# Gated cross-attention and a mixture of eight experts on one core: every expert item runs 512 columns through one straight body

## The chip, the cores and the metric

The kernel runs on one core of one Trainium2 chip. The metric is the device time of an execution in microseconds (us). The kernel before takes 1480.2 us (median of three runs, 1478.54 to 1481.13).

The core's engines each have a sequencer of their own, which works through a program of its own and waits on semaphores: PE (TensorE, the matrix unit), DVE (VectorE), ACT (ScalarE), POOL (GpSimd) and SP (which only issues DMAs here). A profile shows the sequencers' own instructions (branches, register loads) with a q behind the name: PEldq, ACTq, DVEq, POOLq.

## The reference

The input x has 8 x 112 = 896 tokens of 512 numbers. Cut to what matters:

```
x = x + tanh(g_xattn) * cross_attention(layernorm(x), ctx)        # 16 heads
t = layernorm(x)
probs = softmax(t @ router_w)                                      # 8 experts
gates = the 4 largest of a token, divided by their sum
h1 = silu(t @ w1[e]);  h2 = silu(h1 @ w2[e]);  o[e] = h2 @ w3[e]   # 512->1024->1024->512
x = x + tanh(g_ffn) * sum over e of gates[:, e] * o[e]
```

All is float32. The kernel computes only the four chosen experts of each token.

## The kernel before, in words

`program` builds two parts, one behind the other: `build_attention` (to about 600 us) and `build_experts`, which alone is changed. A product of two float32 matrices is made by `three_pass` (lines 30 to 34) from three matmuls on rounded high parts and low parts: high x high, high x low, low x high. So a value that feeds a matmul is written twice, as `..._hi` by ACT and as `..._lo` by DVE.

Routing (lines 994 to 1042) gives each expert the list of its tokens. A list holds at most CAP = 512 of them; an expert with more gets a further item. There are at least 8 items, and in this run 8, one for each expert. The number of items is read from memory by every engine (`items_count`, line 831), since it is known only on the chip, and every engine then runs a loop on a register, `Fori(0, items)`: SP at line 869, POOL at 903, ACT at 954, DVE at 1118 and PE at 1206. The engines meet through semaphores whose targets are computed from the loop register w.

An item of the loop is this:

- The gathered tokens lie transposed in `xT_hi` and `xT_lo` (4 blocks of 128 partitions x 512 columns, a column for each place in the list).
- Layer 1: for m from 0 to 7, PE accumulates 4 k-blocks x 3 passes = 12 matmuls into `bank_h[m % 3]`. ACT applies Silu twice, to `h_full` and to `h_hi` (lines 961, 962), and DVE subtracts for `h_lo` (line 1122). PE waits at m >= 3 for h_lo of m - 3, since the bank is used again.
- Layer 2: for m from 8 to 15 the same with 8 k-blocks, 24 matmuls each.
- Layer 3: for four weight units u, for each block i of 128 tokens, 2 x 3 matmuls of 512 columns into `bank_y[i]`. Here the tokens are the stationary side, so their number sets the number of blocks.
- ACT scales the four blocks of y by the gate into `y_sb` (line 978), and POOL adds the rows to the output with four indirect DMAs (line 908). When these have landed it increments `y_free` (line 911); DVE waits for that at m = 4 of the next item before it copies `idx` and `gate` (lines 1127 to 1130).
- Beside it the weights of later units are loaded by SP and split into high and low by ACT and DVE (`unit`), and the next item's list is made: DVE writes a one-hot matrix for each of 8 batches (`hot`, line 1052), PE multiplies it with the table of rows (`lists_of`, line 1181, behind m = 2 to 9), DVE makes indices of it, POOL gathers the rows (line 899) and PE transposes them (`turn`, line 1191).

The width. A list mostly has fewer than 512 tokens. Routing therefore writes `width_no`, for each item the smallest of the widths 384, 416, 448, 480 and 512 that holds its list, as a number from 0 to 4 (lines 1109 to 1113). `by_width` (line 836) is called by ACT, DVE and PE at the top of each item: it loads the number into a register of the sequencer (line 838) and chooses with a chain of `If ... Else` (line 844) among five copies of the item's body, `layers(width)`, which lie one behind the other in the program. The copy for 512 comes first, the one for 384 last. With fewer than 512 columns the moving side of layers 1 and 2 is narrower, and with 384 layer 3 has three blocks. The gather, the lists and the scatter are of 512 rows for any width. From the shapes in the trace, the eight items have the widths 512, 480, 448, 448, 384, 512, 448, 480.

The order of the work inside a body is written out by hand through the points m and u at which things are placed (`TURN_H`, `TURN_W`, `LAG`).

Of the kernel before, what the change touches and what calls it, by code (L numbers as in the profile page):

```python
# [14 lines left out]
P = 128  # L15
# [655 lines left out]
WIDTHS = tuple(range(CAP - P, CAP + 1, 32))  # L671
# [12 lines left out]
def build_experts(nc, io, out, keep):  # L684

    acc, ident, ffn_gate = keep["acc"], keep["ident"], keep["ffn_gate"]
    assert B * S <= CAP + WIDTHS[0]
    with ExitStack() as ctx:
        def sb(name, shape, dt=F32):
            return ctx.enter_context(nc.sbuf_tensor(name, shape, dt))  # L690
# [22 lines left out]
        width_no = sb("width_no", [1, NIT], mybir.dt.int32)  # L713
# [10 lines left out]
        def rb(name, shape, dt=F32):  # L724
            return routing.enter_context(nc.sbuf_tensor(name, shape, dt))
# [34 lines left out]
        width_f = rb("width_f", [1, E])  # L760
# [74 lines left out]

        def by_width(eng, w, layers):

            no = eng.value_load(width_no[0:1, bass.ds(w, 1)], min_val=0, max_val=len(WIDTHS) - 1)

            def choose(at):  # L840
                if at == 0:
                    layers(WIDTHS[0])
                    return
                with eng.If(no > at - 1):
                    layers(WIDTHS[at])
                with eng.Else():
                    choose(at - 1)

            choose(len(WIDTHS) - 1)

# [63 lines left out]
        def _(act):  # L914
# [39 lines left out]
            with act.Fori(0, items) as w:  # L954
                def layers(width):
                    for m in range(2 * FK):
                        n = 2 * FK * w + m
                        act.wait_ge(h_done, n + 1)
                        if m >= 2:
                            act.wait_ge(h_ready, n - 1)  # L960
                        nc.scalar.activation(h_full[:, m % 2, 0:width], bank_h[m % 3][:, 0:width], ACT.Silu)  # L961
                        nc.scalar.activation(h_hi[m // FK][:, m % FK, 0:width], bank_h[m % 3][:, 0:width], ACT.Silu).then_inc(h_hi_ready, 1)  # L962
                        if m >= FK or m % 2:
                            unit(w, AHEAD + unit_of(m))
                        if m in TURN_H:
                            turned(w + 1, TURN_H.index(m))
                    for u in range(NU - 4, NU):
                        unit(w, AHEAD + u)
                        if u in TURN_W:
                            turned(w + 1, len(TURN_H) + TURN_W.index(u))  # L970
                    act.wait_ge(cur_ready, w + 1)
                    blocks = -(-width // P)
                    for i in range(blocks):
                        act.wait_ge(y_done, BLK * w + i + 1 + BLK)
                        if i == 0:
                            act.wait_ge(y_free, w + 1)
                        rows = min(P, width - i * P)
                        nc.scalar.activation(y_sb[0:rows, i, :], bank_y[i][0:rows, :], ACT.Copy,  # L978
                                             scale=gate[0:rows, i:i + 1]).then_inc(y_ready, 1 if i < blocks - 1 else BLK - i)

                by_width(act, w, layers)

        @block.vector
        def _(dve):
# [122 lines left out]
            v.tensor_tensor(row_tab[:, E:2 * E, :, 3], gate_ovf[:], row_tab[:, E:2 * E, :, 2].bitcast(F32), ALU.subtract)  # L1107

            v.tensor_scalar(width_no[:, E:NIT], count[0:1, :], 0.0, None, ALU.mult)
            then(v.tensor_scalar(width_f[:], count[0:1, :], float(WIDTHS[0]), None, ALU.is_gt))  # L1110
            for width in WIDTHS[1:-1]:
                then(v.scalar_tensor_tensor(out=width_f[:], in0=count[0:1, :], scalar=float(width), in1=width_f[:], op0=ALU.is_gt, op1=ALU.add))
            v.tensor_copy(width_no[:, 0:E], width_f[:]).then_inc(tables_ready, 1)
# [4 lines left out]
            with dve.Fori(0, items) as w:  # L1118
                def layers(width):
                    for m in range(2 * FK):  # L1120
                        dve.wait_ge(h_hi_ready, 2 * FK * w + m + 1)
                        v.tensor_tensor(h_lo[m // FK][:, m % FK, 0:width], h_full[:, m % 2, 0:width], h_hi[m // FK][:, m % FK, 0:width].bitcast(F32),  # L1122
                                        ALU.subtract).then_inc(h_ready, 1)
                        if m >= FK or m % 2:
                            unit(w, AHEAD + unit_of(m))
                        if m == FK // 2:
                            dve.wait_ge(y_free, w + 1)
                            dve.wait_ge(list_step, 4 * w + 4)
                            v.tensor_copy(idx[:], idx_next[:])
                            v.tensor_copy(gate[:], gate_next[:]).then_inc(cur_ready, 1)  # L1130
                        if m < B:
                            hot(w + 1, m)
                        if m == B + LAG:
                            dve.wait_ge(cur_ready, w + 1)
                            make_list(w + 1)
                        if m in TURN_H:
                            turned(w + 1, TURN_H.index(m))
                    for u in range(NU - 4, NU):
                        unit(w, AHEAD + u)
                        if u in TURN_W:  # L1140
                            turned(w + 1, len(TURN_H) + TURN_W.index(u))

                by_width(dve, w, layers)

        @block.tensor
        def _(pe):
# [59 lines left out]
            with pe.Fori(0, items) as w:  # L1206
                pe.wait_ge(xT_ready, BLK * w + BLK)
                def layers(width):
                    for m in range(2 * FK):
                        layer2 = m >= FK  # L1210
                        n = 2 * FK * w + m
                        u = unit_of(m)
                        pe.wait_ge(unit_lo, NU * w + u + 1)
                        if m >= 3:
                            pe.wait_ge(h_ready, n - 2)
                        kk = FK if layer2 else DK
                        for k in range(kk):
                            if m == FK:
                                pe.wait_ge(h_ready, 2 * FK * w + k + 1)
                            at = slice(k * P, k * P + P) if layer2 else slice(k * 2 * P + (m % 2) * P, k * 2 * P + (m % 2) * P + P)  # L1220
                            src_hi = h_hi[0][:, k, 0:width] if layer2 else xT_hi[:, k, 0:width]
                            src_lo = h_lo[0][:, k, 0:width] if layer2 else xT_lo[:, k, 0:width]
                            last = three_pass(mm, bank_h[m % 3][:, 0:width], w_hi[:, u % RING, at], w_lo[:, u % RING, at], src_hi, src_lo,
                                              k == 0, k == kk - 1)
                        last.then_inc(h_done, 1)
                        if LAG <= m < B + LAG:
                            lists_of(w + 1, m - LAG)
                        if m in TURN_H:
                            turn(w + 1, TURN_H.index(m))
                    blocks = -(-width // P)  # L1230
                    for u in range(12, NU):
                        pe.wait_ge(unit_lo, NU * w + u + 1)
                        for i in range(blocks):
                            for c in range(2):
                                k = 2 * (u - 12) + c
                                if i == 0:
                                    pe.wait_ge(h_ready, 2 * FK * w + FK + k + 1)
                                at = slice(c * D, (c + 1) * D)
                                tok = slice(i * P, min((i + 1) * P, width))
                                last = three_pass(mm, bank_y[i][0:min(P, width - i * P), :], h_hi[1][:, k, tok], h_lo[1][:, k, tok], w_hi[:, u % RING, at], w_lo[:, u % RING, at],  # L1240
                                                  k == 0, k == FK - 1)
                            if u == NU - 1:
                                last.then_inc(y_done, 1 if i < blocks - 1 else BLK - i)
                        if u < NU - 1:
                            last.then_inc(unit_used, 1)
                        if u in TURN_W:
                            turn(w + 1, len(TURN_H) + TURN_W.index(u))

                by_width(pe, w, layers)

# [76 lines left out]
```

## Time and profile before

| what | value |
|---|---|
| median of three runs | 1480.2 us |
| the profiled execution: its span, first to last instruction | 1475.4 us |
| what the median has over the span | 4.8 us |
| PE busy | 1281.9 us, 87% |
| DVE, ACT, POOL busy | 710.8, 649.2, 377.5 us |
| PE idle for "issue" before the first matmul of layer 1 | 70.3 us |
| mean granted TensorE clock | 0.934 of full |
| weight loads | 132 of 512 KB |

The page gives one time for the profiled execution, that of its span. Busy times are shares of the whole span, attention included; what the change touches lies behind 640 us. "issue" is time in which an engine waited for nothing that the profile shows as a releaser: its sequencer had not yet come to the instruction. Durations of matmuls overlap: the array takes the next one before the last has ended. So 0.40 us of duration may stand for a step of 0.23.

### The profile page before, as it was taken

The numbers are of one execution on the slowest core, as the hardware profiler recorded it, in microseconds if no ns is written. First come the engines' busy times: TensorE is split into PE (matmuls) and PEld (weight loads), VectorE is DVE, ScalarE is ACT, GpSimd is POOL, SyncE is SP. The second block draws the span as 40 slices with busy tenths as digits, with TensorE's granted clock in tenths as the row PEclk, the third lists the DMA queues.
The fourth block names the chain that finished last, engine by engine and source line by source line (L and its number), as shares of the span: only waits on it lengthen the run. The fifth ranks groups of instructions, "written<-read, shape, count | busy, mean of one in ns | idle before, by whom it ended". The sixth has DMA issues, their size and how long they took to land.

```text
span 1475.4 us, 19444 instructions
## 1 busy us (share of the span) xinstructions
PE 1281.9 (87%) x6060; PEld 1056.9 (72%) x6061; DVE 710.8 (48%) x1280; ACT 649.2 (44%) x1246; POOL 377.5 (26%) x356
## 2 busy tenths in 40 slices
PE   1698999999899989759989979879669999796994
PEld 1566876787587758638878869669469788695883
DVE  4777647756774776454324424333224433342441
ACT  2566556646665665224334333333234433332441
POOL 2655345426543644210110011101101110111011
PEclk9699999999999999759999989989879999898997
DMA  6120011002000000532442434434414533344242
GB/s 163 43 58 1 1 52 50 0 1 75 25 0 27 25 0 0 185 125 72 128 104 94 136 76 129 111 66 133 116 46 143 131 114 115 74 130 117 73 123 36
DMA packets 47373, 114.33 MB, mean 77 GB/s; under 512 B 6063, under 2 KB 15953, under 8 KB 47169
## 3 DMA queue, kind: packets, MB, share of 16 engines
q1 hardware_dynamic: 39681, 94.23, 20.5%
q0 software_dynamic: 7488, 17.83, 6.5%
q8 instruction: 73, 1.20, 0.4%
q14 instruction: 131, 1.07, 0.3%
HBM read 97.88 MB, written 14.16 MB: 76 GB/s over the span
## 4 chain that ended last, share of the span: by engine, by line
PE 49%; issue 7%; DVE 1%; POOL 1%; DMA 1%; ACTq 0%; ACT 0%; SPq 0%; DVEq 0%; POOLq 0%
PE bank_h L32 12%; PE bank_h L33 11%; PE bank_h L34 11%; PE bank_y L34 4%; PE bank_y L33 4%; PE bank_y L32 4%; PE bank_t L1181 2%; PE bank_t L1191 1%; PE bank_t L1151 1%; PE bank_h L1158 0%; POOL out_x L908 0%; DMA iota<-in_iota 0%; DMA xg<-xn_rows,idx_next 0%; PE bank_t L1198 0%; POOL xg L899 0%
## 5 line engine op out<-in xcount | busy, mean ns | idle before, releaser
L1122 DVE TENSOR_TENSOR h_lo<-h_full,h_hi 128x448 fp32r<-128x448 f32 (+3 forms) x128 | 82.2, 642 | 422.6 <-ACT h_hi L962 422.5
L961 ACT ACTIVATE h_full<-bank_h 128x448 f32<-128x448 f32 (+3 forms) x128 | 71.6, 559 | 308.1 <-PE bank_h L34 308.0
L32 PE MATMUL bank_h<-h_hi,w_hi 128*128 128x448 f32 (+3 forms) x512 | 193.2, 377 | 0.0
L33 PE MATMUL bank_h<-h_lo,w_hi 128*128 128x448 f32 (+3 forms) x512 | 190.5, 372 | 0.0
L34 PE MATMUL bank_h<-h_hi,w_lo 128*128 128x448 f32 (+3 forms) x512 | 190.4, 372 | 0.0
L1047 DVE TENSOR_TENSOR w_lo<-raw,w_hi 128x1024 fp32r<-128x1024 f32 x128 | 156.1, 1225 | 33.4 <-ACT w_hi L935 33.4
L32 PE MATMUL bank_h<-xT_hi,w_hi 128*128 128x448 f32 (+3 forms) x256 | 106.4, 416 | 70.3 <-issue 70.3
L899 POOL DMA_INDIRECT xg<-xn_rows,idx_next x36 | 38.4, 1065 | 417.4 <-DVE idx_next L1071 409.1
L935 ACT ACTIVATE w_hi<-raw 128x1024 fp32r<-128x1024 f32 x132 | 139.3, 1061 | 0.0
L250 POOL TENSOR_TENSOR turned<-turned,sin_q 128x448 f32<-128x448 f32 x96 | 120.1, 1267 | 71.2 <-ACT turned L331 71.2
L257 POOL TENSOR_TENSOR probs<-probs,rinv 112x375 f32<-112x375 f32 x128 | 103.5, 811 | 133.0 <-DVE rinv L439 133.0
L908 POOL DMA_INDIRECT out_x<-y_sb,idx x32 | 50.5, 1579 | 328.2 <-ACT y_sb L978 320.9
L303 ACT ACTIVATE probs<-bank_b,nmax 112x375 f32<-112x375 f32 x128 | 73.5, 575 | 83.9 <-DVE nmax L433 82.1
L32 PEld LDWEIGHTS bank_h<-xT_hi,w_hi 128*128 128x128 f32 x256 | 52.8, 206 | 79.7 <-issue 73.9
L34 PEld LDWEIGHTS bank_h<-h_hi,w_lo 128*128 128x128 f32 x512 | 96.2, 188 | 12.2
L32 PEld LDWEIGHTS bank_h<-h_hi,w_hi 128*128 128x128 f32 x512 | 96.3, 188 | 11.5
L33 PEld LDWEIGHTS bank_h<-h_lo,w_hi 128*128 128x128 f32 x512 | 96.2, 188 | 11.5
L33 PE MATMUL bank_h<-xT_lo,w_hi 128*128 128x448 f32 (+3 forms) x256 | 101.3, 396 | 0.0
L34 PE MATMUL bank_h<-xT_hi,w_lo 128*128 128x448 f32 (+3 forms) x256 | 100.8, 394 | 0.0
L32 PE MATMUL bank_y<-w_hi,h_hi 128*128 128x512 f32 x248 | 99.5, 401 | 0.0
L34 PE MATMUL bank_y<-w_hi,h_lo 128*128 128x512 f32 x248 | 98.4, 397 | 0.0
L33 PE MATMUL bank_y<-w_lo,h_hi 128*128 128x512 f32 x248 | 97.8, 395 | 0.0
(211 smaller groups left out, 2693.8 us busy)
## 6 DMA issues: line engine op xcount, KB each, us to landing
raw<-in_units SPq DMA_DIRECT2D x132, 512.0 KB, 3.5
wq_raw<-in_wq SPq DMA_DIRECT2D x16, 256.0 KB, 2.7
wo<-in_wo SPq DMA_DIRECT2D x16, 256.0 KB, 2.7
wc_raw<-in_wc SPq DMA_DIRECT2D x16, 192.0 KB, 2.7
acc<-in_x SPq DMA_DIRECT2D x4, 448.0 KB, 6.0
out_x<-acc SPq DMA_DIRECT2D x1, 1792.0 KB, 12.4
xn_rows<-xn SPq DMA_DIRECT2D x1, 1792.0 KB, 15.7
wqr<-in_wqr SPq DMA_DIRECT2D x16, 96.0 KB, 2.9
```

The source lines that it names most:

```text
L32: mm(out, lhs_hi, rhs_hi, start=first, stop=False)
L33: mm(out, lhs_hi, rhs_lo, start=False, stop=False)
L34: return mm(out, lhs_lo, rhs_hi, start=False, stop=last)
L250: pool.tensor_tensor(v, v, sin_q[:, i:i + 1, :].to_broadcast([P, B // 2, S]), ALU.mult).then_inc(sine_ready, 1)
L257: pool.tensor_tensor(probs[:, hh, :], probs[:, hh, :], rinv[:, hh:hh + 1].to_broadcast([S, L]), ALU.mult).then_inc(prob_ready, 1)
L303: nc.scalar.activation(probs[:, hh, :], score_bank(b, hh)[0:S, 0:L], ACT.Exp, bias=nmax[:, hh:hh + 1], accum_out=rowsum[:, hh:hh + 1]).the ...
L899: pool.indirect_dma_start(xg[:, i, :], None, xn_rows, bass.IndirectOffsetOnAxis(ap=idx_next[:, i:i + 1], axis=0)).then_inc(gathered[i], 16)
L908: pool.indirect_dma_start(sum_rows, bass.IndirectOffsetOnAxis(ap=idx[:, i:i + 1], axis=0), y_sb[:, i, :], None, compute_op=ALU.add).then_i ...
L935: nc.scalar.activation(w_hi[:, u % RING, :], raw[:, u % RAW, :], ACT.Copy).then_inc(unit_hi, 1)
L961: nc.scalar.activation(h_full[:, m % 2, 0:width], bank_h[m % 3][:, 0:width], ACT.Silu)
L1047: v.tensor_tensor(w_lo[:, u % RING, :], raw[:, u % RAW, :], w_hi[:, u % RING, :].bitcast(F32), ALU.subtract).then_inc(unit_lo, 1)
L1122: v.tensor_tensor(h_lo[m // FK][:, m % FK, 0:width], h_full[:, m % 2, 0:width], h_hi[m // FK][:, m % FK, 0:width].bitcast(F32), ALU.subtra ...
```

## The change

`width_no`, `width_f`, `WIDTHS`, the instructions that fill them and `by_width` leave the program. ACT, DVE and PE have one body each, that for 512 columns and four blocks, straight in the loop. The semaphore that told that the tables are ready is incremented by an instruction of its own.

```diff
-        def by_width(eng, w, layers):
-
-            no = eng.value_load(width_no[0:1, bass.ds(w, 1)], min_val=0, max_val=len(WIDTHS) - 1)
-
-            def choose(at):
-                if at == 0:
-                    layers(WIDTHS[0])
-                    return
-                with eng.If(no > at - 1):
-                    layers(WIDTHS[at])
-                with eng.Else():
-                    choose(at - 1)
-
-            choose(len(WIDTHS) - 1)
...
             with act.Fori(0, items) as w:
-                def layers(width):
-                    for m in range(2 * FK):
...
-                        nc.scalar.activation(h_full[:, m % 2, 0:width], bank_h[m % 3][:, 0:width], ACT.Silu)
...
-                by_width(act, w, layers)
+                for m in range(2 * FK):
...
+                    nc.scalar.activation(h_full[:, m % 2, :], bank_h[m % 3][:, :], ACT.Silu)
...
+                for i in range(BLK):
+                    act.wait_ge(y_done, BLK * w + i + 1 + BLK)
...
-            v.tensor_tensor(row_tab[:, E:2 * E, :, 3], gate_ovf[:], row_tab[:, E:2 * E, :, 2].bitcast(F32), ALU.subtract)
-
-            v.tensor_scalar(width_no[:, E:NIT], count[0:1, :], 0.0, None, ALU.mult)
-            then(v.tensor_scalar(width_f[:], count[0:1, :], float(WIDTHS[0]), None, ALU.is_gt))
-            for width in WIDTHS[1:-1]:
-                then(v.scalar_tensor_tensor(out=width_f[:], in0=count[0:1, :], scalar=float(width), in1=width_f[:], op0=ALU.is_gt, op1=ALU.add))
-            v.tensor_copy(width_no[:, 0:E], width_f[:]).then_inc(tables_ready, 1)
+            then(v.tensor_tensor(row_tab[:, E:2 * E, :, 3], gate_ovf[:], row_tab[:, E:2 * E, :, 2].bitcast(F32), ALU.subtract))
+
+            dve.sem_inc(tables_ready, 1)
...
             with pe.Fori(0, items) as w:
                 pe.wait_ge(xT_ready, BLK * w + BLK)
-                def layers(width):
...
-                            src_hi = h_hi[0][:, k, 0:width] if layer2 else xT_hi[:, k, 0:width]
...
-                        for i in range(blocks):
...
-                by_width(pe, w, layers)
+                for m in range(2 * FK):
...
+                        src_hi = h_hi[0][:, k, 0:CAP] if layer2 else xT_hi[:, k, 0:CAP]
...
+                    for i in range(BLK):
```

DVE's body (`h_lo`, line 1122) is changed in the same way. Waits, their order and the loops of SP and POOL stay as they are.

## Rows read from the trace of the kernel before

**Rows 1.** Items, boundaries between them, tail: busy time of the engines, by window.

```profile
core 0: us, PE busy (x) PEld busy (x) DVE busy (x) ACT busy (x) POOL busy (x), PEclk, DMA share, GB/s
658.05:755.24 97.19, 97.11 (x432) 78.65 (x432) 37.08 (x51) 37.39 (x57) 4.06 (x4) 0.98 0.34 108
755.24:768.86 13.62, 9.13 (x41) 7.71 (x41) 1.97 (x4) 5.21 (x9) 6.32 (x4) 0.96 0.62 82
853.50:864.07 10.57, 0.00 (x0) 0.00 (x1) 0.00 (x0) 0.68 (x1) 6.30 (x4) 0.64 0.71 90
...
864.07:870.00 5.93, 5.93 (x16) 5.28 (x17) 0.00 (x0) 1.86 (x3) 0.00 (x0) 0.50 0.23 41
...
952.91:968.87 15.96, 0.00 (x1) 0.01 (x1) 0.00 (x0) 1.09 (x2) 6.33 (x4) 0.58 0.55 75
...
1056.64:1082.94 26.30, 0.00 (x2) 0.01 (x1) 0.00 (x0) 1.97 (x2) 6.32 (x4) 0.59 0.37 49
...
1157.88:1159.14 1.26, 0.00 (x1) 0.00 (x1) 0.00 (x0) 0.69 (x1) 0.00 (x0) 1.00 0.10 33
1159.14:1254.59 95.45, 95.36 (x432) 77.30 (x432) 37.14 (x51) 38.12 (x57) 10.31 (x8) 1.00 0.40 111
1254.59:1272.30 17.71, 8.48 (x41) 7.69 (x41) 1.91 (x4) 5.11 (x9) 6.30 (x4) 0.82 0.48 64
...
1352.25:1363.73 11.48, 0.00 (x0) 0.01 (x1) 0.00 (x0) 0.68 (x1) 6.33 (x4) 0.61 0.71 91
...
1456.40:1475.40 19.00, 0.00 (x0) 0.00 (x0) 0.00 (x0) 0.68 (x1) 6.32 (x4) 0.61 0.44 56
```

**Rows 2.** Layer 2's matmuls from 750 us on, by width: busy us, mean ns.

```profile
L33 PE MATMUL bank_h<-h_lo,w_hi 128*128 128x448 f32 x192 | 69.8, 363 | 0.0
...
L33 PE MATMUL bank_h<-h_lo,w_hi 128*128 128x480 f32 x128 | 48.5, 379 | 0.0
...
L33 PE MATMUL bank_h<-h_lo,w_hi 128*128 128x512 f32 x64 | 25.4, 396 | 0.0
...
L33 PE MATMUL bank_h<-h_lo,w_hi 128*128 128x384 f32 x64 | 21.5, 336 | 0.0
```

**Rows 3.** PE's branches: duration ns (min/median/max), first and last start us.

```profile
L844 PEldq COMPARE_BRANCH  x26: 70/3524/5828, 657.8 to 1452.0; - x26
...
L1206 PEldq COMPARE_BRANCH  x8: 85/4510/5080, 754.3 to 1455.8; - x8
...
L1206 PEldq COMPARE_BRANCH  x1: 4352/4352/4352, 1153.6 to 1153.6; - x1
...
L520 PEldq COMPARE_BRANCH  x4: 76/210/242, 190.8 to 600.3; - x4
```

**Rows 4.** Chain of waits before item 0 and before item 5: start us, us.

```profile
650.64 3.81 DMA xg<-xn_rows,idx_next
...
656.99 1.06 issue
...
1157.88 1.26 issue
```

**Rows 5.** Sequencers' instructions and the table load at two boundaries, by line.

```profile
L954 ACTq COMPARE_BRANCH  x1: 50/50/50, 1158.1 to 1158.1; - x1
L954 ACTq FUSED_REGOPS  x1: 56/56/56, 1161.3 to 1161.3; - x1
...
1162.09 1.28 ACT L961 ACT_TABLE_LOAD   x1 [3.42 <-issue]
...
L954 ACTq COMPARE_BRANCH  x1: 55/55/55, 857.1 to 857.1; - x1
L954 ACTq FUSED_REGOPS  x1: 56/56/56, 862.0 to 862.0; - x1
...
L911 POOLq EVENT_SEMAPHORE  x1: 17/17/17, 1171.1 to 1171.1; - x1
...
L1128 DVEq ALU_OP  x1: 40/40/40, 1175.5 to 1175.5; - x1
```

More of the change, by code:

```diff
@@ L670 @@
 BLK = CAP // P
-WIDTHS = tuple(range(CAP - P, CAP + 1, 32))
 MAXOVF = TOPK * B * S // (CAP + 1)
@@ L686, in build_experts @@
     acc, ident, ffn_gate = keep["acc"], keep["ident"], keep["ffn_gate"]
-    assert B * S <= CAP + WIDTHS[0]
     with ExitStack() as ctx:
@@ L712, in build_experts @@
         experts = sb("experts", [1, NIT], mybir.dt.int32)
-        width_no = sb("width_no", [1, NIT], mybir.dt.int32)
         n_items = sb("n_items", [1, 1], mybir.dt.int32)
@@ L759, in build_experts @@
         items_f = rb("items_f", [P, NIT])
-        width_f = rb("width_f", [1, E])
         gate_ovf = rb("gate_ovf", [S, E, B])
@@ L954, in _ @@
             with act.Fori(0, items) as w:
-                def layers(width):
-                    for m in range(2 * FK):
[L957 to L960, printed above, removed]
-                        nc.scalar.activation(h_full[:, m % 2, 0:width], bank_h[m % 3][:, 0:width], ACT.Silu)
[L962 to L972, printed above, removed]
-                    for i in range(blocks):
[L974 to L979, printed above, removed]
@@ L981, in _ @@
-                by_width(act, w, layers)
+                for m in range(2 * FK):
+                    n = 2 * FK * w + m
+                    act.wait_ge(h_done, n + 1)
+                    if m >= 2:
+                        act.wait_ge(h_ready, n - 1)
+                    nc.scalar.activation(h_full[:, m % 2, :], bank_h[m % 3][:, :], ACT.Silu)
+                    nc.scalar.activation(h_hi[m // FK][:, m % FK, :], bank_h[m % 3][:, :], ACT.Silu).then_inc(h_hi_ready, 1)
+                    if m >= FK or m % 2:
+                        unit(w, AHEAD + unit_of(m))
+                    if m in TURN_H:
+                        turned(w + 1, TURN_H.index(m))
@@ new lines, in _ @@
+                for u in range(NU - 4, NU):
+                    unit(w, AHEAD + u)
+                    if u in TURN_W:
+                        turned(w + 1, len(TURN_H) + TURN_W.index(u))
+                act.wait_ge(cur_ready, w + 1)
+                for i in range(BLK):
+                    act.wait_ge(y_done, BLK * w + i + 1 + BLK)
+                    if i == 0:
+                        act.wait_ge(y_free, w + 1)
+                    nc.scalar.activation(y_sb[:, i, :], bank_y[i][:, :], ACT.Copy, scale=gate[:, i:i + 1]).then_inc(y_ready, 1)
@@ L1118, in _ @@
             with dve.Fori(0, items) as w:
-                def layers(width):
[L1120 to L1141, printed above, removed]
@@ L1143, in _ @@
-                by_width(dve, w, layers)
+                for m in range(2 * FK):
+                    dve.wait_ge(h_hi_ready, 2 * FK * w + m + 1)
+                    v.tensor_tensor(h_lo[m // FK][:, m % FK, 0:CAP], h_full[:, m % 2, 0:CAP], h_hi[m // FK][:, m % FK, 0:CAP].bitcast(F32),
+                                    ALU.subtract).then_inc(h_ready, 1)
+                    if m >= FK or m % 2:
+                        unit(w, AHEAD + unit_of(m))
+                    if m == FK // 2:
+                        dve.wait_ge(y_free, w + 1)
+                        dve.wait_ge(list_step, 4 * w + 4)
+                        v.tensor_copy(idx[:], idx_next[:])
+                        v.tensor_copy(gate[:], gate_next[:]).then_inc(cur_ready, 1)
+                    if m < B:
+                        hot(w + 1, m)
+                    if m == B + LAG:
+                        dve.wait_ge(cur_ready, w + 1)
+                        make_list(w + 1)
+                    if m in TURN_H:
+                        turned(w + 1, TURN_H.index(m))
@@ L1145, in _ @@
+                for u in range(NU - 4, NU):
+                    unit(w, AHEAD + u)
+                    if u in TURN_W:
+                        turned(w + 1, len(TURN_H) + TURN_W.index(u))
         @block.tensor
@@ L1207, in _ @@
                 pe.wait_ge(xT_ready, BLK * w + BLK)
[L1208 to L1220, printed above, removed]
-                            src_hi = h_hi[0][:, k, 0:width] if layer2 else xT_hi[:, k, 0:width]
[L1222 to L1247, printed above, removed]
@@ L1249, in _ @@
-                by_width(pe, w, layers)
+                for m in range(2 * FK):
+                    layer2 = m >= FK
+                    n = 2 * FK * w + m
+                    u = unit_of(m)
+                    pe.wait_ge(unit_lo, NU * w + u + 1)
+                    if m >= 3:
+                        pe.wait_ge(h_ready, n - 2)
+                    kk = FK if layer2 else DK
+                    for k in range(kk):
+                        if m == FK:
+                            pe.wait_ge(h_ready, 2 * FK * w + k + 1)
+                        at = slice(k * P, k * P + P) if layer2 else slice(k * 2 * P + (m % 2) * P, k * 2 * P + (m % 2) * P + P)
+                        src_hi = h_hi[0][:, k, 0:CAP] if layer2 else xT_hi[:, k, 0:CAP]
+                        src_lo = h_lo[0][:, k, 0:CAP] if layer2 else xT_lo[:, k, 0:CAP]
+                        last = three_pass(mm, bank_h[m % 3][:, 0:CAP], w_hi[:, u % RING, at], w_lo[:, u % RING, at], src_hi, src_lo,
+                                          k == 0, k == kk - 1)
+                    last.then_inc(h_done, 1)
+                    if LAG <= m < B + LAG:
+                        lists_of(w + 1, m - LAG)
+                    if m in TURN_H:
+                        turn(w + 1, TURN_H.index(m))
@@ new lines, in _ @@
+                for u in range(12, NU):
+                    pe.wait_ge(unit_lo, NU * w + u + 1)
+                    for i in range(BLK):
+                        for c in range(2):
+                            k = 2 * (u - 12) + c
+                            if i == 0:
+                                pe.wait_ge(h_ready, 2 * FK * w + FK + k + 1)
+                            at = slice(c * D, (c + 1) * D)
+                            tok = slice(i * P, (i + 1) * P)
+                            last = three_pass(mm, bank_y[i][:, :], h_hi[1][:, k, tok], h_lo[1][:, k, tok], w_hi[:, u % RING, at], w_lo[:, u % RING, at],
+                                              k == 0, k == FK - 1)
+                        if u == NU - 1:
+                            last.then_inc(y_done, 1)
+                    if u < NU - 1:
+                        last.then_inc(unit_used, 1)
+                    if u in TURN_W:
+                        turn(w + 1, len(TURN_H) + TURN_W.index(u))
```

## The prediction

> **What bounds the kernel now.** I read the chain of waits first. From 658 us on, in the expert items, it runs along TensorE (PE) and is broken only by idle pieces called "issue". Then I cut the stretch at those pieces [rows 1]: eight items with seven boundaries between them. Inside an item PE is the bound: item 5, one of the two items of width 512, takes 95.45 us with PE busy for 95.36 of them at granted clock 1.00. Item 0, the other, takes 97.19 us because it starts at the low clock. At the boundaries PE does nothing for long. Window minus PE busy, in order: 4.49, 10.57, 15.96, 26.30, 1.26, 9.23 and 11.48 us, in sum 79.3 us. In the boundary of 17.71 us (and that of 13.62) PE did start early, ran some 36 matmuls and then stood still, waiting for late engines; in the others it did not start.
>
 The widths of the items in order are 512, 480, 448, 448, 384, 512, 448, 480 (from the shapes). A boundary's idle time goes with how many branches are taken: from 448 to 384, where every comparison of the chain sends the sequencer on to the next arm, it is 26.30; from 384, the last body in the program, to 512, the first, only the back edge is taken, and it is 1.26. That boundary is the witness for this change: it alone does what all seven will do.
>
> **The change part by part.** I sum against the profiled span, 1475.4 us. The median of the runs shown is 1480.2, so 4.8 us lie around the span; I keep them.
>
> *Wider items.* Each item has 96 matmuls in layer 1 and 192 in layer 2 whose moving width is the item's. Mean durations by width are 336 (384), 363 (448), 379 (480) and 396 ns (512) [rows 2]. To 512: three items of 448 gain 3 x 288 x 33 ns = 28.5 us, two of 480 gain 2 x 288 x 17 ns = 9.8, one of 384 gains 288 x 60 ns = 17.3. The item of 384 ran three token blocks in layer 3; the fourth adds 24 matmuls, at 95.45/432 = 0.22 us each 5.3 us. Together 60.9 us, all of it on PE, which is the path. ACT and DVE have room: in item 5 each is busy 37 to 38 us of 95. Their wider instructions are costed at nothing, and item 5 is the proof, since it runs exactly them.
>
> *Branches removed.* From item 0's last matmul (755.24) to the last matmul of all (1456.40) are 701.16 us. Seven full items, at item 5's rate, are 7 x 95.45 = 668.15. At the old widths they would be 668.15 - 60.9 = 607.3, so the idle time and its aftermath were 701.2 - 607.3 = 93.9 us: 79.3 of idle, and 14.6 over six boundaries of slow restart. The row for that: after the boundary of 10.57 us PE ran 5.93 us at clock 0.50, worth some 3 us at full clock [rows 1]. The clock was at the lower of its levels (1.2 of 2.4 GHz) there, and at the full one for all of item 5, behind the 1.26 us one, so shorter gaps give this back as well.
>
> *What stays at a boundary.* On PE: the back edge, the wait for xT_ready, the first weight load. In the witness the back edge was issued at 1153.6, took 4.35 us and ended at 1158.0, while PE's last matmul ended at 1157.88. So the sequencer ran 4.3 us ahead of the array and the fetch was covered nearly whole. Behind it came only the load of width_no and the comparisons, and the first matmul began at 1157.88 + 1.26 = 1159.14 [rows 3, 4]. These leave the program: PE would have begun near 1158.25, a gap of 0.4 us. That is the gap g if the back edge still misses. The other reading is that it no longer misses. In the attention loop, one straight body as well, it takes 0.21 us at the median of four, and the shortest of the expert loop's eight took 0.085 [rows 3]. Then g is about 0, as the sequencer comes back to the loop top 4 us early. I take g = 0.15, nearer to the straight loop, which the new loop is. Bounds: 0 and 1.26.
>
> The Trainium skill bears on this (page "Runtime: NRT & Kernel Launch", section "Instruction fetch mechanics"): a taken branch to code outside the window held by the engine stalls for a fetch, and it gives PE an instruction memory of 2048 instructions. The straight body (432 weight loads, 432 matmuls and their waits) would fit, and the back edge would be short: g = 0. The same section also speaks of only two 16 KiB pages; by that every back edge misses, and g = 0.4. The trace shows both lengths, 0.21 and 4.35 us.
>
> *First item.* PE waits for xT_ready until 656.99 and begins 1.06 us later, behind the same load and comparison [rows 4]. Without them it begins at about 657.1: -0.95 us, bounds 0 and -1.0.
>
> *The other engines at a boundary.* ACT issues its back edge at 1158.1, goes on at 1161.3 and begins its table load at 1162.09 [rows 5]; without the load and comparison that is near 1161.5. From there Silu, Silu, DVE's h_lo and the first onehot take about 1.3 + 0.5 + 0.6 + 0.7 + 0.6 = 3.7 us, estimated from the witness's own steps, so onehot is there at 1165.2, 7.3 us behind PE's end. PE asks for it after three groups of twelve matmuls, some 8.5 us behind its end. Slack 1.2 us: cost nothing; the fourth group asks for h_lo later still. DVE has no work of the body's last groups and turns earlier than both. POOL's scatter of the item before is done at 1171.1, and DVE, which waits for it before it copies idx, is there at 1175.5 [rows 5]: an item that begins a microsecond sooner still finds 3 us. SP's, POOL's loops had no branch by width and don't change; weights are read as in item 5, without a wait.
>
> *The table of widths.* Six small DVE instructions and two waits, about 1 us, near 651. They lie beside the gather's transfer, which lasts to 654.45 [rows 4]. Gain 0; if that cover were not there, -1 us. The semaphore increment in their place costs nothing that shows.
>
> *Tail.* 19.0 us from the last matmul to the end [rows 1], the same scatters: 0.
>
> Sum: 1475.4 + 60.9 - 93.9 + 7 x 0.15 - 0.95 = 1442.5, and with 4.8 around it 1447.3 us, 2.2% faster. Going the other way: 657.1 + 97.19 + 7 x 95.6 + 19.0 = 1442.5.
>
> **The rivals.**
> *A: the back edge misses and shows a little.* g from 0.4 (the witness without its load) to 1.26 (the witness as it is, if the load was not what filled it). The other back edges on PE took up to 5.08 us, 0.7 more than the witness's; that adds to g. Span 1444.3 to 1450.2, time 1449 to 1455. For it: the median over the eight back edges is 4.5 us. Against it: all of those came from bodies far from the loop's top.
> *B: ACT is late.* After the 480-wide item ACT's back edge took from 857.1 to 862.0, 4.9 us against 3.2 [rows 5]. With 1.7 us more the onehot comes 0.5 us after PE asks for it, at every boundary; with the restart up to 0.9 us. 7 x 0.9 = 6.3: about 1453.6. Against it: behind the 512 wide bodies it was 3.2 us in the witness too, and all bodies will be alike.
> *C: slower, or no gain.* The sequencer does not run ahead in the new loop, so a fetch of 4.35 to 5.08 us stands open at every boundary. g would be 4.7 to 5.4; the change stops paying at g = (33.0 + 0.95)/7 = 4.85, where 33.0 = 93.9 - 60.9. With g = 5.4 the span is 1479.3, time 1484; if the clock falls as well, up to 2 us more a boundary, about 1498. For it: 60.9 us of added work is certain, what it buys is not. Against it: the witness's 4.3 us of run-ahead; the last wait in the body lies 24 matmuls before its end.
> The Trainium skill puts a compare-and-branch at about 108 ns ("Advanced Engine Details and Errata", section "Control Flow Timing"). By that the gaps would not be the branches', nothing would be given back and the span would be 1475.4 + 60.9 = 1536. The rows speak against it with 3.5 us at the median.
>
> **How the numbers follow.** Forecast (g up to 0.4, 1446 to 1449): 0.66. A: 0.18. B: 0.09. C: 0.04. The rest, 0.03, between A and C. The likeliest gives 1447.3. The range takes in A and B and a little less than the sum on the low side (0.05 of chance: the time around the span may shrink with the program): 1444 to 1456. A change under 0.2%, about 3 us, can't be told from none. Faster 0.95, same 0.02, slower 0.03.
>
> **What would show it.** Right: windows of 95.4 to 95.6 us for each item at clock 1.00; PE idle under 0.5 us at each of seven boundaries; no branches other than the back edge; PE's first expert matmul near 657.1. A shows as a back edge of 4 to 5 us and gaps of 0.4 to 1.3. B shows as PE stopping behind its 36th matmul of an item for DVE's onehot. Wrong: gaps near 5 us, or a granted clock under 0.9 in unbroken work, which none of the items in the rows shows.

## The result, and the profile after

The changed kernel takes 1441.24 us (median of four, 1440.26 to 1441.8), before 1479.37 beside it (1477.62 to 1481.13). The ratio is 0.9745 (95% interval 0.9731 to 0.9759): 38 us or 2.5% faster. The forecast was 1447.3 with a range of 1444 to 1456, so the direction and most of the size were right and the time lies 2.8 us below the range.

The page of the kernel after, with span, busy times by engine, and in section 5 the first layer's first matmul with the idle time before it (busy, mean | idle, releaser):

```profile
span 1438.4 us, 19311 instructions
PE 1323.9 (92%) x6084; PEld 1058.6 (74%) x6084; DVE 717.4 (50%) x1273; ACT 660.7 (46%) x1246; POOL 376.0 (26%) x356
...
L32 PE MATMUL bank_h<-xT_hi,w_hi 128*128 128x512 f32 x256 | 105.1, 411 | 1.5 <-DVE xT_lo L1052 1.5
```

PE is busy for 42 us more and the span is 37 us shorter. The 70.3 us of "issue" before this matmul are gone; what is left, 1.5 us, is the wait for the first item's transposed tokens.

The items by window, columns as in [rows 1]; these answer to the items and the tail there:

```profile
657.61:754.72 97.11, 97.11 (x433) 78.97 (x434) 37.06 (x51) 37.56 (x56) 4.04 (x4) 0.98 0.33 110
754.72:849.69 94.97, 94.97 (x433) 77.28 (x433) 37.07 (x51) 38.78 (x57) 10.31 (x8) 1.00 0.39 111
1324.55:1419.52 94.97, 94.97 (x433) 77.08 (x431) 37.07 (x51) 38.78 (x57) 10.37 (x8) 1.00 0.32 88
1419.52:1438.40 18.88, 0.15 (x1) 0.00 (x0) 0.00 (x0) 0.69 (x1) 6.33 (x4) 0.59 0.43 56
```

An item is 94.97 us from its first matmul to the next item's first, PE is busy for all of it, and the windows touch: there is no boundary left. The chain of waits over the first boundary shows that too (start us, us):

```profile
754.49 0.23 PE bank_y L34
754.72 0.23 PE bank_h L32
754.95 0.23 PE bank_h L33
```

The next item's first matmul follows the last one's in the ordinary step of 0.23 us. The back edges of PE (all eight) and of ACT (at this boundary; the next instruction of its sequencer is the third line), which answer to [rows 3] and [rows 5]:

```profile
L1174 PEldq COMPARE_BRANCH  x8: 76/207/215, 750.5 to 1415.4; - x8
...
L935 ACTq COMPARE_BRANCH  x1: 50/50/50, 754.8 to 754.8; - x1
L935 ACTq FUSED_REGOPS  x1: 50/50/50, 755.1 to 755.1; - x1
```

PE's back edge takes 0.21 us at each of the seven boundaries (the shortest of the eight, 0.08 us, is the last, which leaves the loop), where it took 4.5 at the median, and ACT goes on 0.3 us behind its own, where it took 3.2 to 4.9. The queue that brings PE's code moved 10 packets in place of 73, the one of the other engines 41 in place of 131:

```profile
q14 instruction: 41, 0.34, 0.1%
q8 instruction: 10, 0.16, 0.0%
```

Each packet of PE's queue (q8) has 16 KB. In the kernel before, 10 of them were moved within the single gap of 26.30 us (1056 to 1083 us). In the changed kernel none is moved behind 735 us, though seven more items are run there.

### The profile page after: what moved, and what is told of

The parts are those of the page before. It is cut to its first block, busy times and chain, and to the rows that moved or that the text cites. A ratio compares the mean times of both kernels' runs of the same rounds, so it can differ in the third digit from the quotient of the medians.

```text
span 1438.4 us, 19311 instructions
## 1 busy us (share of the span) xinstructions
PE 1323.9 (92%) x6084; PEld 1058.6 (74%) x6084; DVE 717.4 (50%) x1273; ACT 660.7 (46%) x1246; POOL 376.0 (26%) x356
## 4 chain that ended last, share of the span: by engine, by line
PE 55%; POOL 1%; DMA 1%; DVE 1%; issue 0%; SPq 0%; ACT 0%; DVEq 0%; POOLq 0%
PE bank_h L32 13%; PE bank_h L34 13%; PE bank_h L33 13%; PE bank_y L32 4%; PE bank_y L33 4%; PE bank_y L34 4%; PE bank_t L1149 2%; PE bank_t L1159 1%; PE bank_t L1119 1%; PE bank_h L1126 0%; POOL out_x L889 0%; DMA iota<-in_iota 0%; PE bank_t L1166 0%; DMA xg<-xn_rows,idx_next 0%; POOL xg L880 0%
## 5 line engine op out<-in xcount | busy, mean ns | idle before, releaser
L1092 DVE TENSOR_TENSOR h_lo<-h_full,h_hi 128x512 fp32r<-128x512 f32 x128 | 88.7, 693 | 381.2 <-ACT h_hi L942 381.2
L941 ACT ACTIVATE h_full<-bank_h 128x512 f32<-128x512 f32 x128 | 76.6, 599 | 339.4 <-PE bank_h L34 339.4
L34 PE MATMUL bank_h<-h_hi,w_lo 128*128 128x512 f32 x512 | 203.8, 398 | 0.0
L32 PE MATMUL bank_h<-h_hi,w_hi 128*128 128x512 f32 x512 | 203.6, 398 | 0.0
L33 PE MATMUL bank_h<-h_lo,w_hi 128*128 128x512 f32 x512 | 202.0, 395 | 0.0
L250 POOL TENSOR_TENSOR turned<-turned,sin_q 128x448 f32<-128x448 f32 x96 | 120.1, 1269 | 70.3 <-ACT turned L331 70.3
L32 PE MATMUL bank_h<-xT_hi,w_hi 128*128 128x512 f32 x256 | 105.1, 411 | 1.5 <-DVE xT_lo L1052 1.5
L32 PE MATMUL bank_y<-w_hi,h_hi 128*128 128x512 f32 x256 | 103.4, 404 | 0.0
L33 PE MATMUL bank_h<-xT_lo,w_hi 128*128 128x512 f32 x256 | 102.1, 399 | 0.0
L34 PE MATMUL bank_h<-xT_hi,w_lo 128*128 128x512 f32 x256 | 101.9, 398 | 0.0
L575 PE MATMUL bank_g<-roped,g_mat 128*128 128x448 f32 x192 | 82.2, 577 | 7.5 <-DVE roped L423 7.5
```

The lines of the kernel that those rows point to most:

```text
L32: mm(out, lhs_hi, rhs_hi, start=first, stop=False)
L33: mm(out, lhs_hi, rhs_lo, start=False, stop=False)
L34: return mm(out, lhs_lo, rhs_hi, start=False, stop=last)
L250: pool.tensor_tensor(v, v, sin_q[:, i:i + 1, :].to_broadcast([P, B // 2, S]), ALU.mult).then_inc(sine_ready, 1)
L575: last = mm(bank_g[1 - c][:, 0:TC], g_mat[:, k % 2, i, :], roped[:, c, i, :], start=(i == 0), stop=(i == QC - 1))
L941: nc.scalar.activation(h_full[:, m % 2, :], bank_h[m % 3][:, :], ACT.Silu)
```

## The experiments

```profile
L1206 PEldq COMPARE_BRANCH  x1: 260/260/260, 754.3 to 754.3; - x1
L1206 PEldq COMPARE_BRANCH  x1: 224/224/224, 1250.5 to 1250.5; - x1
```

The rivals are that it was the comparisons, the register load, or one engine's branches alone. Each kernel ran four times beside before.

| kernel | span | median | ratio to before (95%) |
|---|---|---|---|
| changed kernel | 1438.4 | 1441.24 | 0.9745 (0.9731 to 0.9759) |
| e1_all_512 | 1465.0 | 1467.59 | 0.9915 (0.9899 to 0.9932) |
| e2_pe_arms | 1459.7 | 1461.88 | 0.9879 (0.9862 to 0.9895) |
| e3_act_dve_arms | 1501.4 | 1504.71 | 1.017 (1.0153 to 1.0187) |
| e4_pe_two | 1409.0 | 1409.06 | 0.9516 (0.95 to 0.9532) |
| e5_pe_three | 1427.5 | 1428.8 | 0.9675 (0.9646 to 0.9704) |
| e6_all_448 | 1367.4 | 1367.84 | 0.925 (0.9233 to 0.9268) |
| e7_reg_load | 1440.4 | 1443.04 | 0.9764 (0.9746 to 0.9783) |
| e8_two_all | 1410.3 | 1410.58 | 0.954 (0.9522 to 0.9559) |

**e1_all_512.** The arms stay in the program, but only the first is taken.

```diff
-            v.tensor_copy(width_no[:, 0:E], width_f[:]).then_inc(tables_ready, 1)
+            then(v.tensor_scalar(width_no[:, 0:E], width_f[:], 0.0, float(len(WIDTHS) - 1), ALU.mult, ALU.add))
+            dve.sem_inc(tables_ready, 1)
```

> The kernel before, but width_no is 4 for every item, so that every engine always takes the first arm (512 columns) and leaves it by the jump over the four other arms. Same arithmetic as the changed kernel; what differs is the register load, one comparison, the jump out and the back edge. Theory 'code fetch' (a taken branch costs microseconds where its target is not in the engine's instruction store, 0.2 us where it is): as at the boundary from item 0 to 1 of before, PE's jump out takes 0.2 to 3.3 us and is covered by its 4 us of run-ahead, PE starts within 0.5 us, but ACT goes through jump out and back edge one after the other (3 us each), comes some 7 us late, and PE stops behind 36 matmuls for 2 to 3 us. Span 1450 to 1462, against 1438.4 for the changed kernel. Rival 'comparisons' (the microseconds belong to the comparisons that lead to the narrow arms): nothing of that is left, span 1439 to 1446.

Span 1465.0, 3 us above the range that the theory gave and 19 above the rival's: the microseconds are not those of the comparisons. The waits (total us, times, longest), ACT's back edge at the first boundary, PE's branches and the two code queues:

```profile
ACT L961 <- issue: 43.7, 8, 6.5
PE bank_t L1182 <- DVE onehot L1052: 12.9, 7, 2.5
...
L954 ACTq COMPARE_BRANCH  x1: 60/60/60, 759.3 to 759.3; - x1
L954 ACTq FUSED_REGOPS  x1: 50/50/50, 762.4 to 762.4; - x1
...
L844 PEldq COMPARE_BRANCH  x16: 77/128/3734, 659.5 to 1441.5; - x16
L1207 PEldq COMPARE_BRANCH  x8: 82/213/255, 756.0 to 1441.9; - x8
...
q14 instruction: 80, 0.66, 0.2%
q8 instruction: 12, 0.20, 0.1%
```

ACT is late at every boundary, with 3.1 us for the back edge alone, and PE stops seven times behind its 36th matmul for DVE's one-hot matrix, as rival B of the prediction had it. An item took 97.0 to 99.3 us from one such group to the next, where the changed kernel takes 95.0. So on ACT dead code between a loop's end and its top costs time although it is never run: 2.4 to 2.8 us for the jump out and 2.9 to 3.1 for the back edge at every turn, with 80 packets in the queue of the other engines where the changed kernel has 41.

On PE it does not, though four dead bodies lie there too. Its jump out of the first item took 3.7 us, every later one under 0.2, every back edge 0.21 to 0.26 (the row's 0.08 is the exit), and its queue moved 12 packets in all, none behind 760 us. Why PE is spared and ACT is not stays open.

The span lies above my range. PE stood 12.9 us in seven stops, 1.8 each, where I had put 2 to 3, but an item became 3.3 us longer. What I left out is the restart: behind the stop of 2.36 us before 1061.4 us the granted clock was 0.56 of full from 1061.5 to 1065.3, with steps of 0.43 us in place of 0.23. Behind the shortest stop, 1.17 us before 767.3, it was 1.00. The first item also began 2.1 us later than in the changed kernel, 0.9 of that for register load and comparison.

**e2_pe_arms and e3_act_dve_arms.** The two halves. In e2 `by_width` is left on PE alone; in e3 on ACT and DVE alone, each arm with the same 512-column body.

```diff
# e2_pe_arms
-                by_width(act, w, layers)
+                layers(CAP)
...
-                by_width(dve, w, layers)
+                layers(CAP)
```

```diff
# e3_act_dve_arms
-                by_width(act, w, layers)
+                by_width(act, w, lambda width: layers(CAP))
...
-                by_width(dve, w, layers)
+                by_width(dve, w, lambda width: layers(CAP))
...
-                by_width(pe, w, layers)
+                layers(CAP)
```

> Five widths and the chain of arms on PE alone; ACT and DVE have the straight body of 512 columns. Theory 'code fetch, PE's own': PE's boundaries stay as before where PE's sequencer was late (near 10.6, 16, 26, 1.3, 11.5 us) and shrink to about 1 us at the two where it waited for ACT and DVE (13.6 and 17.7 us before). Span 1475.4 - 12 - 5 = 1456 to 1462. Rival 'ACT was the late one at every boundary': the gaps on PE shrink to about 1 us everywhere, span 1475.4 - 79 - 15 + 7 = about 1390.

> The other half: PE has the straight body of 512 columns; ACT and DVE choose among five arms as before, each arm holding the same body of 512 columns. Theory: ACT's sequencer is 9 to 21 us behind PE's end at six of seven boundaries and PE, which starts at once, stops behind its 36th matmul for ACT's lateness + 3.7 - 8.5 us: 4, 5, 11, 16, 0, 8, 7 us, in sum 51, and up to 2.4 us each for the low clock behind the longer ones: span 1488 to 1502. Rival 'ACT's branches lie beside PE's work': span 1438 to 1442.

Both spans lie in the ranges of the theory. Waits in e2, then in e3:

```profile
PE bank_h L32 <- issue: 70.7, 8, 25.9
ACT L961 <- issue: 0.3, 1, 0.3
```

```profile
ACT L961 <- issue: 72.9, 8, 15.6
PE bank_t L1181 <- DVE onehot L1052: 44.8, 6, 11.5
```

In e2 PE stands as long as before (70.7 against 70.3 us) with ACT never late. In e3 PE starts each item at once and stands 44.8 us later on. Each engine's branches are enough by themselves. They don't add, because they lie beside each other: taking them from ACT and DVE alone was worth 1475.4 - 1459.7 = 15.7 us (17.9 by the medians), and taking them from PE alone, where the widths go with them, makes the kernel 26 us slower (25 by the medians). Only the two together give 37 (38). ACT's and DVE's branches were never taken apart, so which of the two engines holds PE is read from the waits alone.

**e4_pe_two, e5_pe_three and e8_two_all.** How much code an engine holds. e4 and e5 are e2 with fewer widths; e8 is before with two widths.

```diff
-WIDTHS = tuple(range(CAP - P, CAP + 1, 32))
+WIDTHS = (448, 512)          # e4_pe_two, e8_two_all
+WIDTHS = (384, 448, 512)     # e5_pe_three
```

> Two widths, 448 and 512, on PE alone; ACT and DVE straight with 512 columns (columns that PE leaves out are of places behind the end of a list, whose rows go nowhere). Four of eight items run at 448, each 8.5 us less on PE: -34 us against the changed kernel. Theory 'code fetch with a store that holds two bodies of PE (some 1900 instructions)': every branch takes 0.2 us and PE's run-ahead covers the register load; span 1404 to 1409, faster than both kernels. Theory 'code fetch, the store holds one body and little more': some 4 to 5 us at each of four boundaries into 448, 1.3 us at two into 512: span 1425 to 1436.

> As the kernel with two widths on PE (span 1409.0), with a third arm of 384 columns on PE, used by one item of eight; ACT and DVE straight. On PE that item is 17.3 + 5.6 - 8.5 = 14 us shorter, so without any gap the span would be 1395. Theory 'store of PE between two and three bodies': three bodies of some 900 instructions (2700) don't fit, and the arms evict each other: fetches of 3.5 to 5 us come back at most boundaries, those into 448 some 5 to 10 us, into 384 some 15: span 1415 to 1440, and the instruction queue q8 moves 50 to 75 packets (30 with two arms, 73 with five). Rival 'the taken branches cost by their number, not by what is stored': one more comparison for 448 at four boundaries, 0.1 to 0.2 us each: span 1396 to 1400.

> Two widths, 448 and 512, on all three engines, against two on PE alone (span 1409.0). ACT's two bodies are wide of 512 instructions or not: with all 512 wide arms of five it paid 3 us for the jump out and 3 us for the back edge at every turn. If the two bodies of ACT don't fit its store, PE stops behind 36 matmuls at most boundaries for 2 to 6 us: span 1425 to 1445. Rival 'ACT's two bodies are held, as PE's are': 1408 to 1412.

e4 is faster than both kernels: 4.8% under before, and 1409.06 against 1441.24 us of the changed one, 2.2%. Its waits, PE's branches and the queue of PE's code, then the same of e5:

```profile
PE bank_h L32 <- issue: 5.9, 4, 2.4
...
L844 PEldq COMPARE_BRANCH  x12: 77/180/4409, 659.1 to 1385.3; - x12
L1206 PEldq COMPARE_BRANCH  x8: 82/219/4336, 757.1 to 1385.6; - x8
...
q8 instruction: 30, 0.49, 0.1%
```

```profile
PE bank_h L32 <- issue: 32.1, 6, 11.5
...
L844 PEldq COMPARE_BRANCH  x19: 70/192/5126, 657.5 to 1403.9; - x19
L1206 PEldq COMPARE_BRANCH  x8: 82/2268/4828, 755.0 to 1404.3; - x8
...
q8 instruction: 51, 0.84, 0.3%
```

With two bodies the median branch takes 0.2 us. Three single ones still take 3.4 to 4.4 us, but PE stands only 5.9 us in all, since its sequencer runs ahead. The third arm, used by one item of eight, raises the standing from 5.9 to 32.1 us and costs 18.5 us of span, though by my estimate from mean durations it saves PE 14 us of work. One more comparison was put at 0.1 to 0.2 us and doesn't explain that; more code does, and the packets of PE's code queue go 10, 30, 51, 73 with one, two, three and five bodies. What counts is the bodies that take turns, and not all that stand in the program: e1 has five on PE, runs one, and moves 12. The theory's range held for both (1404 to 1409, at its upper edge, and 1415 to 1440).

Its reason, a store that holds two bodies of PE, did not hold. Behind 630 us e4 moved 24 packets where the changed kernel moved 4: none from 941 to 1110 us, where two items run at 448 as the one before them, and 12 behind 1110, where the widths change. So PE fetches a body again when the width changes. With two bodies nearly all of that lies beside the work; why it no longer does with three stays open. For e8 the rival was right: the queue of the other engines moved 5 packets behind 630 us, where the changed kernel moved 3, so ACT's and DVE's two bodies are held, and e8 costs the same as e4 within 1.5 us.

The Trainium skill ("Runtime: NRT & Kernel Launch", section "Instruction fetch mechanics") gives PE a store of 2048 instructions and the other engines 512. A body of PE is 864 matmuls and weight loads and its waits, some 900, so by that page two fit and three don't. The standing agrees with it, 5.9 and 32.1 us; the packets don't, since with two bodies PE fetched again at changes of width. The second statement of that section, that there are only two 16 KiB pages, would have every back edge of the changed kernel fetch again, and here the measurement decides against it: 0.21 us on PE at all seven boundaries, and no packet in its queue behind 735 us. The 108 ns that the Trainium skill gives for a compare-and-branch ("Advanced Engine Details and Errata", section "Control Flow Timing") fit none of the taken branches here: PE's records have 0.17 us at least, and those of ACT's back edges 0.05 to 0.06, with the wait behind the record.

**e6_all_448.** The straight body with 448 columns on all three engines. It leaves out the last 64 places of every list, so it is a measurement and no kernel to use.

```diff
-                by_width(pe, w, layers)        # and act, dve
+                layers(448)
```

> The straight body with 448 columns in place of 512 on PE, ACT and DVE for all items; the places 448 to 511 of a list are left out of the three layers. No branch by width. It prices the width term alone: my term was 288 x 33 ns = 9.5 us an item from mean durations; the steps of a group of 24 matmuls (6.06 us at 512, 5.39 at 448) say 8.5. Eight items: span 1438.4 - 76 = 1362 by the first, 1438.4 - 68 = 1370 by the second. Rival 'something else than PE's columns paces an item': less than half of that, above 1400.

Two groups of the one-hot matmuls of successive items, first in e6, then in the changed kernel:

```profile
754.73 0.34 PE bank_t L1181 x4
840.53 0.34 PE bank_t L1181 x4
```

```profile
763.12 0.34 PE bank_t L1149 x4
858.12 0.34 PE bank_t L1149 x4
```

85.8 against 95.0 us an item: 64 columns cost 9.2 us, between my two figures (9.5 from mean durations, 8.5 from steps). The span is 71.0 us less, inside the bracket of 68 to 76. The width term of the prediction is right for 448 to within 0.3 us an item; the steps for 480 and 384 were not measured by themselves.

**e7_reg_load.** The changed kernel with one register load per item and engine.

```diff
                 pe.wait_ge(xT_ready, BLK * w + BLK)
+                pe.value_load(experts[0:1, bass.ds(w, 1)], min_val=0, max_val=E - 1)   # and act, dve
```

> The changed kernel with a register load at the top of each item on PE, ACT and DVE, as the load of width_no was (it loads the expert's number, which nothing uses), and no branch by width. Theory 'run-ahead covers it': PE's sequencer is back at the loop top 4 us before the array runs dry, so the load (0.3 us and its check) shows only at item 0: +0.5 to 1.1 us in all. Rival, the reading in the prediction that 0.9 us of the 1.26 us boundary are the load: +0.9 us at each of eight, about +7 us.

Span +2.0 us (+1.8 by the medians): above the 0.5 to 1.1 expected, and far under the rival's 7. The only idle piece at an item's start in the chain of waits is item 0's, and the groups of successive items are again 95.0 us apart:

```profile
658.28 0.90 issue
...
764.69 0.34 PE bank_t L1151 x4
859.68 0.34 PE bank_t L1151 x4
```

The pause behind item 0's input grew from 0.13 to 0.90 us. So the load costs 0.8 us where PE is waiting for its input and nothing where its sequencer is ahead. The rest of the 2.0 us lies before the items (the first group of routing's one-hot matmuls is 0.5 us later) and behind them, where nothing was changed.

## Why the prediction was wrong

The forecast was 6.1 us too long. The mechanism was the right one; two terms of the sum were mis-sized, in the same direction.

*The time around the span: 2.0 of the 6.1 us.* I took 1480.2 - 1475.4 = 4.8 us for a fixed cost around the span. It was two things: an execution of before with a span of 1474.9 us took 1476.94, so 2.0 us lie around it, and the profiled execution was some 2.8 us quicker than the median. Before scatters over 6 us (1475.45 to 1481.73 over 18 executions), the changed kernel over 1.5 (four executions). For the changed kernel the difference of median and profiled span is 2.8 us. The single term of the sum, "I keep them", was mis-sized by 2.0.

*What stays at a boundary: 4.4 us, the step that failed.* I added 7 x (95.45 + 0.15) for items 1 to 7; they took 7 x 94.97. Two errors lie in it. The gap is 0, the lower of my two readings (back edge 0.21 us, and the sequencer 4 us ahead: it comes to the next item's matmuls before the last item's are done). And 95.45 is not what an item costs in an unbroken stream: that window ran from a matmul behind a pause to the end of the last before one, and so held the start of the stream (0.49 us for the first matmul in place of a step of 0.23) and its drain. A lower bound of "g = 0" with this length was therefore no lower bound. It should have been -0.5 an item, 3.4 us under the sum in all.

*First item.* Forecast to begin at 657.1; it began at 657.61. The pause behind the wait fell from 1.06 to 0.13 us, as forecast (0.95), but its input came 0.5 us later, from loads and routing before it that the change doesn't touch. Tail 18.9 against 19.0.

Together: +0.5 - 0.1 - 4.4 - 0.1 = -4.1 on the span (1442.5 to 1438.4), and -2.0 around it.

*What was right.* The wider items: 60.9 us forecast. e6 prices 64 columns at 9.2 us an item against my 9.5. An error in this term would not have shown in the total, though: the 93.9 us of idle time were worked out with it, so the two cancel, and the total rests on the length of an item and on g. The idle time and its aftermath, 93.9 us: nothing of it is left. That each boundary's time was code fetch behind taken branches is shown by e4 and e5 (the number of bodies in turn decides), by e1 (with one comparison and no turns PE's branches hit, while ACT misses at dead arms), by e7 (the register load does not count), and by the packets of the code queues.

*The rivals.* A, a back edge that misses: not in the changed kernel, but in e4 twice. Its argument for, the median of 4.5 us, hides that two of the seven back edges had hit, with 0.26 and 0.22 us. B, ACT late: I took ACT's back edge at 3.2 us, because it was that in the witness, and gave it 0.09. It fell to 0.3 us for the same reason as PE's; B is what happens in e1, where the arms are left in. C, no gain, needs the sequencer not to run ahead; it does, by 4.2 us at the first boundary (branch at 750.5, next item's first matmul at 754.72).

What the range lacked: both unknowns were bounded upward from a witness that still had a miss in it, and the low side got 0.05 of chance although the straight loop in the same trace [rows 3] already showed the hit, and so did the two back edges behind items of 512 columns. The 0.085 us that I read as the shortest back edge is no evidence: it is the eighth, at 1455.8, which leaves the loop.

## What to carry to other kernels

Runtime branches cost by the code behind them: count, for each engine, the instructions of the bodies that take turns, and measure what the arms never taken cost. Here they cost PE next to nothing and ACT 5 to 6 us an item, of which 3.3 reached the time. Two bodies of 900 instructions on PE were cheap and three were not, and the best kernel that computes every list in full was neither the five widths nor the one but two, at 1409 us. When a profile says "issue", look at the sequencers' branches: on PE the wait lies inside the branch's record, on ACT it is the hole behind a record of 0.05 us. Count the packets of the code queues too. If several engines branch, look at all of them, since each alone holds the pipeline. And when an item's length is read between two pauses, take off the start and the drain before it is multiplied.

## What the runs showed that I had not expected

The same back edge took 0.2 us or over 4 us in one kernel, by what had run before it (e4: 0.21 to 0.26 us five times, 4.3 and 3.4 us once each, at the items' boundaries). The two long ones end the first item of 448 columns behind one of 512. Arms that are never run cost 26.6 us in e1, together with the register load and the comparison, and by the waits most of it came through ACT, whose register load (0.3 to 0.9 us an item) is on the path there. Why a single fetch takes 3 us at one time and 5 at another stays open.
